# Three transfers for x, shared fills, a fourth projection ahead, and a reordered first feed-forward

### What is the reference?

```python
def _layernorm(x, eps=1e-05):
    m = jnp.mean(x, axis=-1, keepdims=True)
    v = jnp.var(x, axis=-1, keepdims=True)
    return (x - m) / jnp.sqrt(v + eps)

def attn_a(x, wq, wk, wv, wo):      # 32 query heads of 8, 8 key/value heads
    q, k, v = (x @ wq), (x @ wk), (x @ wv)      # reshaped to heads
    q, k = _rope(q, 10000.0), _rope(k, 10000.0)
    k, v = jnp.repeat(k, 4, axis=2), jnp.repeat(v, 4, axis=2)
    scores = jnp.einsum('bhqd,bhkd->bhqk', q, k) / jnp.sqrt(8.0)    # causal mask
    weight = jax.nn.softmax(scores, axis=-1)
    return jnp.einsum('bhqk,bhkd->bhqd', weight, v) @ wo            # reshaped back

def attn_b(X, ...):                 # 16 heads of 16, with biases, causal
    ...

def ffn(h, w_gate_up, w_down):      # hidden 256, inner 1024
    gate, up = jnp.split(h @ w_gate_up.T, 2, axis=-1)
    return (_silu(gate) * up) @ w_down.T

x = x + attn_a(_layernorm(x), wq, wk, wv, wo)
x = x + ffn(_layernorm(x), w_gate_up, w_down)
x = x + attn_b(_layernorm(x), Wq, bq, Wk, bk, Wv, bv, Wo, bo)
x = x + ffn(_layernorm(x), w_gate_up, w_down)
```

### Which lines change?

In the front, x comes in three transfers (tiles 0 to 1, 2 to 3, 4 to 7) in place of two; statistics, factors and shift follow each of the first two parts, and the statistics of the third come after the rotation of tile 0. The constant rows 64 to 127 of KT are filled for key groups 0 to 4 on VectorE and for the rest on GpSimd. PE runs 9 extra matmuls before its first transpose and 8 before the fourth projection, with no wait ahead of them and a result that nobody reads. PE projects tiles three ahead of the transposes of their parts. ScalarE takes the next tile's part0 ahead of the copy of a transposed tile. At the end of the first attention ScalarE copies the last outputs before it takes the square root. In the first feed-forward the norms of the second chunk come one block m earlier, ScalarE's copies for the second attention come ahead of the wait for the block's matmuls and of the last `h_high`, and the first down tile comes before the first queries.

```diff
 PAIR = 2
+FILLS_DVE = [(0, 2), (2, 5)]
+WARM_FRONT = (9, 8)
+X_PARTS = [(0, 2), (2, 4), (4, 8)]
 WARM_A = [p for p in PLAN_A[PLAN_A.index(("T", 0, 0)):PLAN_A.index(("V", 0, 0))] if p[0] == "S"]
...
-    beside_down = [("K", 0, 0), ("Q", 0, 0), ("V", 0, 0), ("q", 0, 0)] + spread_keys(0, 0)
-    beside_down += [("D", 0, 0), ("K", 0, 1), ("Q", 0, 1), ("V", 0, 1), ("N", 0, 4)] + pairs(0, EARLY_MB)
+    beside_down = [("K", 0, 0), ("Q", 0, 0), ("V", 0, 0), ("D", 0, 0), ("q", 0, 0)] + spread_keys(0, 0)
+    beside_down += [("K", 0, 1), ("Q", 0, 1), ("V", 0, 1), ("N", 0, 4)] + pairs(0, EARLY_MB)
     beside_down += [("D", 0, 1), ("X", 0, 4), ("q", 0, 1)] + spread_keys(0, 1)
...
-        s_in = sems("start", "wide wa wo_a rope wb bias own_rows own_masks zero const pad ones own_ready values_zero "
+        s_in = sems("start", "wide wa wo_a rope wb bias own_rows own_masks zero const pad_dve pad ones own_ready values_zero "
                              "values_one cols pick w_piece split_high split_low")
-        s_x = sems("x", " ".join(f"chunk{c}" for c in range(CHUNKS)))
+        s_x = sems("x", " ".join(f"part{n}" for n in range(len(X_PARTS))))
         LN = [sems(f"ln{n}", "stats aggregated spread ready shifted") for n in range(4)]
...
         def _(sp):
-            def load_x(c):
-                sp.dma_start(x[:, c * CHUNK:(c + 1) * CHUNK, :],
-                             x_rows[:, c * CHUNK:(c + 1) * CHUNK, :]).then_inc(s_x[c], 16)
+            def load_x(n):
+                tiles = slice(*X_PARTS[n])
+                sp.dma_start(x[:, tiles, :], x_rows[:, tiles, :]).then_inc(s_x[n], 16)
...
             load_x(0)
+            load_x(1)
             sp.dma_start(w_qkv_a[:, :, :], w_qkv_a_in.rearrange("(k p) n -> p k n", p=P)).then_inc(s_in.wa, 16)
             sp.dma_start(rope_sb[:, :, :], rope.rearrange("(t p) n -> p t n", p=P)).then_inc(s_in.rope, 16)
-            load_x(1)
+            load_x(2)
...
                 sp.wait_ge(s_in.pad, 3)
+                sp.wait_ge(s_in.pad_dve, len(FILLS_DVE))
                 load_first(sp, 0)
...
                 pool.wait_ge(s_in.pad, b + 1)
-                nc.gpsimd.memset(KT[rows, :, :].bitcast(F32), ONES_PAIR).then_inc(s_in.pad, 1)
+                groups = slice(FILLS_DVE[-1][1] * b, GROUPS_A)
+                nc.gpsimd.memset(KT[rows, groups, :].bitcast(F32), ONES_PAIR).then_inc(s_in.pad, 1)
...
-                pool.wait_ge(LN[0].ready, 2)
+                pool.wait_ge(LN[0].ready, len(X_PARTS))
                 pool.wait_ge(q.xt_ready, t - CHUNK + 1)
...
             pool.wait_ge(s_in.const, 4)
-            for u in range(TILES):
+            part2(qa, 0, parts_a, heads_a)
+            norm_qkv(qa, CHUNK)
+            for u in range(1, TILES):
                 if u + CHUNK < TILES:
...
-                wait(act, LN[0].shifted, t // CHUNK + 1)
+                wait(act, LN[0].shifted, t // PAIR + 1)
                 wait(act, q.xt_ready, t - CHUNK + 1)
...
             def qkv_a(q):
-                for t in range(CHUNK):
-                    norm_qkv(q, t)
+                norm_qkv(q, 0)
+                norm_qkv(q, 1)
+                spread_of(LN[0], X_PARTS[1])
                 copy_xT(q, 0)
                 copy_xT(q, 1)
-                spread_of(LN[0], (CHUNK, TILES))
+                norm_qkv(q, 2)
+                norm_qkv(q, 3)
                 copy_xT(q, 2)
...
                 part0(q, 0, parts_a, heads_a)
+                spread_of(LN[0], X_PARTS[2])
                 for u in range(TILES):
...
                         copy_parts(q, u - 1)
-                    if u + CHUNK < TILES:
-                        copy_xT(q, u + CHUNK)
                     if u + 1 < TILES:
                         part0(q, u + 1, parts_a, heads_a)
+                    if u == 1:
+                        copy_xT(q, CHUNK)
+                    if 0 < u < TILES - CHUNK:
+                        copy_xT(q, u + CHUNK)
                 copy_parts(q, TILES - 1)
...
                 act.wait_ge(s_in.pad, 3)
+                act.wait_ge(s_in.pad_dve, len(FILLS_DVE))
                 load_first(act, TILES // PAIR - 1)
...
                     elif what == "V" and n in LAST_STEP:
+                        copy_o(g, LAST_STEP.index(n))
                         if (g, n) == (GROUPS_A - 1, STEPS - 1):
                             spread_of(LN[1], (0, CHUNK))
-                        copy_o(g, LAST_STEP.index(n))
                     elif what == "O" and g < GROUPS_A - 1:
...
                     for m in range(MC):
+                        if c == chunks - 1 and ln_next is not None and m >= 6:
+                            copy_xT_b(m - 6)
                         act.wait_ge(f.gu_ready, MC * c + m + 1)
...
                                 spread_of(ln_next, (0, CHUNK))
-                            if m >= 6:
-                                copy_xT_b(m - 6)
-                    h_high(c, MC - 1)
                     if c == chunks - 1 and ln_next is not None:
...
                         copy_xT_b(3)
+                    h_high(c, MC - 1)
                     if c + 1 < chunks:
...
-            spread_of(LN[0], (0, CHUNK))
+            spread_of(LN[0], X_PARTS[0])
             qkv_a(qa)
...
-            def factors(ln, tiles):
-                n = 1 if tiles[0] == 0 else 2
+            def factors(ln, tiles, nth=2):
+                n = 1 if tiles[0] == 0 else nth
                 dve.wait_ge(ln.spread, n)
...
                 dve.wait_ge(s_in.values_zero, 1)
-                factors(LN[0], (CHUNK, TILES))
                 own(0)
                 rotate(0)
+                stats_of_input(2)
                 for t in range(TILES):
...
                     rest(q, t, parts_a, heads_a)
+                    if t == 0:
+                        factors(LN[0], X_PARTS[2], 3)
                     if t + 1 < TILES:
...
                                 factors(ln_late, (CHUNK, TILES))
-                            if m >= MC - CHUNK:
-                                norm_ffn(f, rows, tiles, c + 1, m - (MC - CHUNK))
+                            if MC - CHUNK - 1 <= m < MC - 1:
+                                norm_ffn(f, rows, tiles, c + 1, m - (MC - CHUNK - 1))
                         if last and q is not None:
...
-            def stats_of_input(tiles):
-                for t in range(*tiles):
-                    if t % CHUNK == 0:
-                        dve.wait_ge(s_x[t // CHUNK], 16)
+            def stats_of_input(n):
+                dve.wait_ge(s_x[n], 16)
+                for t in range(*X_PARTS[n]):
                     nc.vector.bn_stats(stats[:, t, :], x[:, t, :]).then_inc(LN[0].stats, 1)
-                aggregate(LN[0], tiles)
-
-            stats_of_input((0, CHUNK))
-            factors(LN[0], (0, CHUNK))
-            shift_of(LN[0], (0, CHUNK))
-            stats_of_input((CHUNK, TILES))
+                aggregate(LN[0], X_PARTS[n])
+
+            def fill(n):
+                nc.vector.memset(KT[ROWS_A:P, slice(*FILLS_DVE[n]), :].bitcast(F32), ONES_PAIR).then_inc(s_in.pad_dve, 1)
+
+            fill(0)
+            for n in range(2):
+                stats_of_input(n)
+                factors(LN[0], X_PARTS[n], 2)
+                shift_of(LN[0], X_PARTS[n])
+            fill(1)
             dve.wait_ge(s_in.rope, 16)
...
+                def keep_warm(count):
+
+                    for _ in range(count):
+                        nc.tensor.matmul(PS[:, 7, 0:P], ident[:, :], ident[:, :], start=True, stop=True)
+
+                keep_warm(WARM_FRONT[0])
                 transpose_tile(q, 0)
...
                 project(1)
-                for t in range(TILES):
-                    if t + 2 < TILES:
-                        project(t + 2)
+                project(2)
+                keep_warm(WARM_FRONT[1])
+                project(3)
+                transpose_parts(q, 0)
+                transpose_tile(q, CHUNK)
+                for t in range(1, TILES - 1):
                     if t + CHUNK < TILES:
                         transpose_tile(q, t + CHUNK)
-                    if t < TILES - 1:
-                        transpose_parts(q, t)
+                    transpose_parts(q, t)
+                    if t + 3 < TILES:
+                        project(t + 3)
...
                 def turn(what, g, n):
```

### Where does the old version spend its time?

The page is one execution under the profiler, slowest core; times in us unless marked ns, Lnnn a source line. Parts: engine busy times, 40 slices in busy tenths (PEclk is TensorE's granted clock), DMA queues, the critical chain, the costliest instruction groups (busy, mean ns, idle before and its releaser), DMA issues.

```text
span 454.4 us, 8867 instructions; the slowest of 8 cores (449.6 to 454.4 us)
## 1 busy us (share of the span) xinstructions
PE 410.2 (90%) x3024; PEld 219.6 (48%) x3024; DVE 330.2 (73%) x1046; ACT 265.2 (58%) x431; POOL 106.8 (24%) x190
## 2 busy tenths in 40 slices
PE   0885899999999998999999989999979989999997
PEld 0442232232323232232323377798858866655687
DVE  3577999999999999999985354543544578687443
ACT  2473247578697878787888744412644345476342
POOL 9561013270715353362512112000000000000000
PEclk9997699999999999999999989999999999999999
DMA  5022412013030322121000000000000000000000
GB/s 133 0 61 63 147 39 75 4 43 84 27 102 7 94 96 78 49 63 41 3 3 2 1 0 1 0 1 0 1 1 1 0 1 0 2 1 3 1 1 25
DMA packets 15720, 14.27 MB, mean 31 GB/s; under 512 B 4060, under 2 KB 13596, under 8 KB 15676
## 3 DMA queue, kind: packets, MB, share of 16 engines
q1 hardware_dynamic: 15115, 13.45, 10.1%
q10 hardware_dynamic: 561, 0.25, 0.2%
HBM read 11.14 MB, written 2.36 MB: 30 GB/s over the span
## 4 chain that ended last, share of the span: by engine, by line
PE 64%; DVE 12%; issue 7%; ACT 7%; DMA 4%; SPq 3%; POOL 2%; ACTq 0%; DVEq 0%; POOLq 0%
PE PS L1684 18%; PE PS L1593 10%; PE PS L1560 9%; PE PS L1578 6%; DVE mx L1134 3%; DMA QT<-mT 3%; DVE masked L1122 2%; PE PS L1501 2%; ACT work L846 2%; PE PS L1853 2%; PE PS L1757 2%; PE PS L1803 2%; PE PS L1833 2%; DMA x<-in_x 2%; PE PS L1649 1%
## 5 line engine op out<-in xcount | busy, mean ns | idle before, releaser
L846 ACT ACTIVATE work<-PS 128x1024 f32<-128x1024 f32 (+1 forms) x192 | 147.1, 810 | 47.2 <-PE PS L1578 45.5
L1122 DVE CUSTOM_DVE_ANT_0 masked<-PS,mask_wide 128x128 bf16<-128x128 f32 (+3 forms) x256 | 110.4, 485 | 6.5 <-PE PS L1560 5.4
L1134 DVE TENSOR_REDUCE mx<-PS 128x1 f32<-128x512 f32 x128 | 80.9, 683 | 3.3 <-PE PS L1560 2.9
L1593 PE MATMUL PS<-work,V 128*32 128x512 f32 (+3 forms) x768 | 81.6, 498 | 0.5 <-POOL work L665 0.4
L1560 PE MATMUL PS<-KT,QT 48*128 48x512 bf16 (+3 forms) x336 | 76.6, 329 | 3.5 <-DVE mx L1122 2.1
L665 POOL TENSOR_SCALAR_AFFINE_SELECT work<-work 128x512 f32<-128x512 f32 x64 | 41.1, 643 | 142.8 <-ACT work L846 142.7
L1578 PE MATMUL PS<-QT,KT 51*128 51x512 bf16 (+3 forms) x336 | 60.2, 329 | 2.2 <-DMA QT<-mT 1.3
L1560 PEld LDWEIGHTS PS<-KT,QT 48*128 48x128 bf16 x336 | 23.0, 93 | 68.2 <-DVE mx L1122 35.7
L879 ACT ACTIVATE gate_sb<-PS 128x512 f32<-128x512 f32 (+1 forms) x24 | 12.6, 527 | 44.6 <-PE PS L1684 44.6
L1257 DVE TENSOR_TENSOR h_sb<-gate_sb,PS 128x512 f32<-128x512 f32 (+1 forms) x24 | 14.3, 596 | 32.5 <-ACT gate_sb L879 32.5
L1684 PE MATMUL PS<-xnT_high,w_high 128*128 128x512 f32 (+1 forms) x96 | 34.8, 363 | 0.9 <-DVE xnT_low L1069 0.7
(11 more groups left out here) (180 smaller groups left out, 669.8 us busy)
## 6 DMA issues: line engine op xcount, KB each, us to landing
w_piece<-in_w_gate_up SPq DMA_DIRECT2D x8, 256.0 KB, 3.1
QT<-scratch_a SPq DMA_DIRECT2D x14, 96.0 KB
x<-in_x SPq DMA_DIRECT2D x2, 512.0 KB, 7.5
w_piece<-in_w_down SPq DMA_DIRECT2D x4, 256.0 KB, 2.7
scratch_a<-attn_mem SPq DMA_DIRECT2D x1, 960.0 KB, 4.3
QT<-scratch_a SPq DMA_DIRECT2D x14, 64.0 KB
w_qkv_b<-in_w_qkv_b SPq DMA_DIRECT2D x1, 768.0 KB, 5.4
KT<-scratch_a SPq DMA_DIRECT2D x14, 48.0 KB
```

The source lines that it names most:

```text
L846: nc.scalar.activation(PT[:, step % 3, 2 * half:2 * half + 2, off:NT], PS[:, 2 * half:2 * half + 2, off:NT], ACT.Exp, scale=SCALE_A).then_ ...
L1122: last = nc.vector.tensor_tensor_reduce(out=masked[:, (len(UNITS) * g + n) % 2, x0 * w:(x0 + 1) * w], in0=PS[:, bank, x0 * w:(x0 + 1) * w] ...
L1134: nc.vector.tensor_reduce(dst, PS[:, bank, 0:len(heads) * w].rearrange("p (h k) -> p h k", k=w), axis=AX_X, op=ALU.max).then_inc(s.s_reduc ...
L1593: last = nc.tensor.matmul(PS[32 * h:32 * (h + 1), 6, off:NT], V[:, j, g, :], PT[:, step % 3, h, off:NT], start=(j == 0), stop=(j == 4 * c ...
```

### What were the times without the change?

| | us |
|---|---|
| median of 3 runs | 456.34 (455.21 to 462.4) |
| profiled execution, its own time | 456.25 |
| its span, slowest core | 454.4 |
| spans of the 8 cores | 449.6 to 454.4 |

### What was predicted before the run?

From the first scores on, PE was taken to set the pace almost everywhere, with chained waits in the front and holes in the first feed-forward. 456.3 - 4 - 3.5 = 448.8, with some loss 449.5 us; range 446.0 to 453.5.

### Did it help?

The edit saved 1.3% of the run time.

The changed kernel takes 450.56 us (median of 4 runs, 449.61 to 451.18) against 456.64 us (median of 4 runs) before: the ratio is 0.9872, with a 95% interval of 0.9835 to 0.991. The profiled execution took 451.18 us. On the chips of the experiments most executions of all but one kernel had one or both dies at a lower granted clock, so the medians there say little; the experiments are read by stages of the profile and by the spans of the cores whose mean granted clock was at least 0.969.

What follows compares the result with a forecast made beforehand.

Steps and rivals of the forecast that it cites:

- 4 us from the front: Front, up to the first scores: transfers, shorter chain, matmul rate and moved copy, less added VectorE work, together about 4 us.
- 3.5 from the feed-forward: First feed-forward and the pieces behind it: removing PE's waits of 2.01, 1.10 and 0.80 us saves together about 3.5 us.
- lost on the way: Whole kernel: some of the summed gain will be lost, so 449.5 us in place of 448.8.
- the square root's new place: End of the first attention: ScalarE's output copy ahead of the square root moves the table load behind it; counted as nothing.
- Norms one block earlier, copies ahead, the down tile ahead of the queries: First feed-forward: removes PE's 2.01 us wait, most of 1.10 us, and fills 0.80 us; together about 3.5 us.
- Smaller transfers: Start of the front: a transfer of x with half the bytes should land about 1 us sooner.
- Two tiles in place of four ahead of the first projection: Front: statistics, norms and copies of two tiles, not four, before the first projection save about 1.2 us.
- The rate of the first matmuls: First projection: four matmuls ran at half rate; extra matmuls may win back part of 1.4 us, taken as 0.7.
- The copy of the transposed tile moved: Front's steady part: taking the 0.38 us copy out of ScalarE's chain over about four tiles saves 1.5 us.
- Statistics and fills on VectorE: Front: the third part's statistics and the fill, now on VectorE, give back about 0.5 us of the gain.

### Why was the prediction right on the time, and where it was not?

The prediction was 449.5 us, 4 us from the front and 3.5 from the feed-forward, less something lost on the way. The kernel took 450.56 us against 456.64, a ratio of 0.9872. The main cause of the outcome is the removal of the holes on PE around the first feed-forward: with these edits alone the kernel took 451.08 us, and the cores at a clock of at least 0.969 (called full clock here) took 447.0 us against 451.6, so 4.6 us. The front's edits alone gave 2.4 us by the same measure, and a new order at the end of the first attention took 1.4 back.

That the total came within 1.1 us of the forecast is in part luck. The front gave 1.6 us less than its 4, the feed-forward 1.1 us more than its 3.5, and the 0.7 us "lost on the way" came from no reading; what was lost came from the square root's new place, which the sum had at nothing, and from the front.

**Norms one block earlier, copies ahead, the down tile ahead of the queries: 3.5 us predicted, right in kind, 4.2 to 4.6 measured.** PE waited 2.01 us for the last norm between the chunks; with the norms one block earlier the stretch from the first gate to the first down matmul fell from 28.96 to 26.99 us. The next stage, with the copies moved ahead, fell by 1.0 us and the one after, with the down tile ahead of the queries, by 1.2, against waits of 1.10 and 0.80 us read from the trace. Each share is read from its stage, since the three edits were run together only. Behind the wait of 1.10 us stood one more that the prediction did not count, of 0.56 us on the same core before:

```profile
335.00 1.96 PE L1757 MATMUL PS<-xnT,w_qkv_b 128*128 128x512 f32 x4 [0.56 <-ACT xnT L764]
```

Of the two together, one wait of 0.87 us is left. PE is the busiest engine there, with nothing else in its holes, so a wait removed is time gained, and the last stage behind keeps it: it took 68.98 us before and 68.80 after.

**Smaller transfers: "about 1 us sooner" was mis-sized.** It was read from one core, the slowest. There statistics started at 7.73 us, on four others at 4.4; with halves of 256 KB they start at 3.8 to 4.4 on all. That is 0.3 to 3.6 us a core and 1.6 in the mean (5.72 to 4.09). With tiles 0 to 3 in one transfer again and all else as changed, first scores spread over 30.9 to 35.5 us, in the mean 2.0 later. The metric is the slowest core, so evening out the landing is worth more than its mean: that kernel's cores at full clock took 1.0 us more in the mean, and its one run with all cores at full clock took 452.98 us, 2.4 more than the changed kernel's median.

**Two tiles in place of four ahead of the first projection: 1.2 us predicted, 1.1 measured.** From the start of the statistics to the first projection it took 5.08 us before and 3.95 after, in the mean of the cores. On four cores PE then waited 0.55 to 1.24 us for the projection weights, a wait that the prediction did not name.

**The rate of the first matmuls: 0.7 us predicted, 1.0 measured.** The four matmuls of the first projection took 2.90 us before and 1.53 to 1.56 on seven cores after. Without the 17 extra matmuls they took 2.85 to 2.93 us on seven cores and first scores came 1.0 us later. The Trainium skill, on the page "TensorE: Matmul & The Clock Gate" under "What's actually happening", says that a gate sets the clock by how busy PE has been recently; the run without the extra matmuls agrees, by these durations. On the eighth core of the changed kernel the four took 2.51 us, with a granted clock of 0.64 from 8 to 12 us. It had waited 1.20 us for the projection weights, but another core waited 1.24 us and took 1.56, so the wait by itself does not explain it; its projection started latest of all, at 8.64 us.

**The copy of the transposed tile moved: 1.5 us predicted, 0.7 to 0.9 measured.** With the copy put back first scores came 0.7 us later. The step counted the copy's 0.38 us four times, but from its start to that of the next part only 0.26 to 0.29 us pass (29.06 to 29.34 us on the core read), which makes 1.1. Only part of that was on the chain, as others held tiles up too: in the changed front PE still waits 4.0 us in all for GpSimd's parts, and ScalarE 3.5 us for VectorE's, on the slowest core.

**Statistics and fills on VectorE: 0.5 us predicted, more in fact.** The statistics were on VectorE before as well; new are their place and the fills, 0.91 and 1.34 us. Tile 0's first product starts 4.1 us earlier in the mean (13.95 to 9.87), the first scores only 3.5. As the copy's move gave 0.7 to 0.9 us on that way, the other edits took some 1.4; this is worked out, not measured. On it lie the statistics of the third part, 1.40 us, and their aggregation, 0.38, between the rotation of tile 0 and tile 1; they were not moved by themselves in a run.

**The step that failed: the square root's new place was counted as nothing.** The prediction saw that the table load would move behind the output copy, but put no time on it in its sum. Before, the load of 1.28 us ran while ScalarE waited for the statistics, as on core 3, where 0.99 us of that wait were left behind it:

```profile
261.25 1.28 ACT L750 ACT_TABLE_LOAD   x1
263.52 0.30 ACT L750 ACTIVATE spread<-mean_var,eps 128x4 f32<-128x4 f32 x1 [0.99 <-DVE mean_var L987]
263.73 0.58 ACT L820 ACTIVATE o_sb<-PS 128x512 f32<-128x512 f32 x1
```

After, it starts when the output copy ends, and the square root runs a microsecond after its input is ready (262.49 against 261.49 on core 5). The stretch from the last weighing to the first gate matmul grew from 5.56 to 6.73 us, and with the root alone put back it was 5.44, and the cores at full clock took 444.62 us in place of 446.05. So the cost was 1.2 to 1.4 us. It is small, but of all that was lost on the way it is the part that the trace of before could have told. The Trainium skill, "ScalarE: Activation LUTs", in the section "Step-by-step: what each stage is for", says that the load is placed right before the activation that needs it. The traces agree: it stands right behind whatever ScalarE's stream has ahead of the root. The same page, under "What ACT_TABLE_LOAD costs", gives about 1283 ns for the load and about 1380 ns of drain; here the load took 1.28 us, and no drain of that size shows, as it started 0.02 us after the copy (260.58 + 0.60 = 261.18) and the root ran at its end (261.20 + 1.28 = 262.48).

**The front's gain does not arrive whole.** It is 3.5 us at the first scores (3.7 with the front alone) and, with the front alone, 2.4 at the end. In the same way, with tiles 0 to 3 of x in one transfer again the first scores came 2.0 us later and the end only 1.0. In the first attention PE waits longer for the row maxima that come back by DMA (QT<-mT): the longest such wait was 0.3 to 0.8 us on the cores of the kernel before and of the feed-forward alone, 0.6 to 1.9 with the new front, and the total 1.1 us before and 2.1 after in the mean. On core 5 of the changed kernel the windows, and the waits of PE from 155 to 170 us, read (columns: stretch, length, busy time and instructions of PE, PE's loads, DVE, ACT and POOL, granted clock, DMA share, GB/s; then total, times, longest):

```profile
160.00:162.00 2.00, 0.94 (x11) 0.38 (x15) 0.95 (x5) 0.67 (x2) 1.34 (x5) 1.00 0.05 18
162.00:169.00 7.00, 7.00 (x41) 1.98 (x41) 4.79 (x17) 4.35 (x7) 3.10 (x4) 0.54 0.12 39
169.00:174.00 5.00, 4.76 (x49) 1.66 (x48) 4.48 (x15) 3.82 (x7) 3.37 (x9) 0.97 0.20 64
```

```profile
PE PS L1608 <- DMA QT<-mT: 1.3, 1, 1.3
```

PE was idle for 1.3 us, and the granted clock was then 0.54 for 7 us, which is close to the lower of its two levels. Four profiled cores had such a wait of 1.3 us or more, all with the new front, and on each the weighing stretch took 202.6 to 206.7 us; on all the others but two it took 199.5 to 201.2. The two are cores of the changed kernel whose clock fell earlier, from 118 us on, without so long a wait (0.9 and 0.7 us; 203.2 and 202.5). Why these transfers come later when the front is earlier was not tried. The trace shows what stands ahead of them on SyncE's queue: weight loads of 256, 768 and 256 KB, issued from 151.76 us on, and the two transfers of the maxima at 153.17. On this core the load of 768 KB landed after 7.0 us and the one behind it after 8.7, against 5.4 and 7.1 on the slowest core before. That the maxima wait for these loads fits, but no run moved them.

### What carries over to other kernels?

Look first for holes on the engine that is busiest, in stages where it has nothing else to do: moving the norms by one block in VectorE's stream removed 2.0 us here, and with the two edits beside it 4.6 us reached the end. Before a copy is moved ahead of a function of another table, see what the table load was hiding behind; moved out of a wait, it cost 1.2 to 1.4 us here, about its own length of 1.28. On several cores read each landing on every core, since the slowest core's is the one that counts, and a row of one core mis-sizes the mean.

### What did the runs show of the hardware?

- A first transfer of 512 KB, with weights behind it, landed unevenly over the cores: statistics on the first started between 4.3 and 7.7 us, in the three kernels that have one of 512 KB for the first four tiles; halves of 256 KB let them start at 3.8 to 4.4 us in all the others.
- Extra matmuls that ended at 6.84 us did not keep PE at its rate until 11.09: the four projection matmuls took 2.90 us. Over all profiled cores with the extra matmuls, which ended at 6.2 to 6.8 us, the four took 1.53 to 1.89 us on the 34 where they began by 8.5, and 2.51 to 2.90 on the 6 where they began at 8.64 or later.
- In the kernel before, the windows gave a granted clock of 1.00 from 10 to 15 us on the core whose projection matmuls ran at half their later rate. In an early stretch the durations of the matmuls tell more than the column of the clock.
